# Activation tables loaded by hand, and a weight sum and a key projection moved behind x_dbl

## The chip, the cores and the metric

One Trainium2 chip; the program runs on 8 cores. Core c works on batch c // 2 and on one half of that batch's 512 positions. The metric is the device time of the slowest core in microseconds.

## The reference

Four gated residual steps on x (4 batches, 512 positions, 512 features), in this order:

```python
x = x + tanh(g_xattn[0]) * ssm(ctx_1024, layernorm(x))       # state space model; z = layernorm(x) gates its output
x = x + tanh(g_ffn[0])   * bitnet_ffn(layernorm(x))          # ternary weights, 8 bit rows, Walsh-Hadamard before down
x = x + tanh(g_xattn[1]) * cross_attention(layernorm(x), ctx_1024, positions)   # 32 heads of 16, axial rope
x = x + tanh(g_ffn[1])   * int8_linear(layernorm(x))         # ternary weight, absmax rows
```

The state space model, where the change lies, is cut to this:

```python
u = silu(conv(in_proj_w @ ctx) + conv_b)            # 4 taps
x_dbl = x_proj_w @ u                                # dt_lo (16 rows), B (16), C (16)
delta = softplus(dt_proj_w @ dt_lo + dt_proj_b)
A = -exp(A_log)
state = state * exp(delta * A) + (delta * u) * B    # along the sequence, 16 states
y = (sum over states of state * C + D * u) * silu(z)
```

A ternary weight is clip(round(w / mean|w|), -1, 1): its rounding needs the mean of |w| over the whole weight.

## The kernel before

Each engine has a program of its own, written out by hand, and semaphores join them; nothing reorders an engine's list. The features of the state space model (512) are four tiles of 128 partitions, e = 0 to 3; the sequence lies along the free dimension. All weights are loaded in the order of the list on SP's queue: the scan's context and weights first, then the key weights, the gate weight's first piece, x_all and the rest.

The start. TensorE runs 11 matmuls on zeros (keep_warm, L388), the in-projection (L409), the key projections of tiles 0 and 1 (project, L392), and the x_dbl matmuls, one for each e as soon as its SiLU is there (L419). The third key projection stands ahead of the last of them. Behind x_dbl stand the four dt matmuls (L425) and the fourth key projection. VectorE adds three taps of the convolution to each tile (L1016); ScalarE makes the first tap (last_tap, L752) and the SiLU (activate, L756). ScalarE also sums |w| of the gate weight's first chunk ahead of the last SiLU (sum_chunk, L734), then loads the exp table with an exponential of one column (L777), and copies dt and B, C out of PSUM (L781, L782). On VectorE stand, behind the convolution, the rope of two key tiles (rotate, L1000 to L1003), the remainder r1 of B and C (L1022), the rope of the third tile, the moments of x_all (L975), the relu half of softplus (L1030), the rope of the fourth tile, and then delta = relu + log (L1040) and delta * u (L1042), tile by tile. ScalarE's half of softplus is Abs (L785), Exp (L790) and Ln (L795).

The activation tables. ScalarE holds one set of functions at a time. Here the loads are put in automatically, ahead of each function whose set is not there: for Tanh and Exp, for Sin, for Silu, for Exp (at L777), for Ln (at L795), for Exp again (at L828), for Silu behind the scans (at L836), and for Exp of the softmax (at L923).

The scan stage. There are 64 steps k = 4 n + e, for 16 states n and four tiles e. In each, ScalarE makes the decay exp(delta * A) (L828), the input is delta * u * B, made by VectorE (drive, L1085) or, for nine of the states, by GpSimd (L1396), VectorE scans (L1105), GpSimd multiplies by C (L1388), and TensorE sums the states (L446). ScalarE may be three decays ahead of the scans. Between the steps lies work on the ternary weights, at steps that a table names: on ScalarE "sum" (|w| of a chunk) and "round" (round_chunk, L739), on VectorE "cut" (L1061) and "floor" (L1067). At state TOTAL_AT[w] TensorE adds up the sums of weight w over the partitions, and behind the scan of step 4 * TOTAL_AT[w] VectorE makes the scale (scale_weight, L1054 to L1056), for which the first rounding of w waits. The table is

```python
TOTAL_AT = (2, 8, 14)
GATE_EARLY = 1
spread_work(act_work, "sum", GATE, (1, 4, 6), GATE_EARLY)
spread_work(act_work, "round", GATE, (10, 12, 15, 18))
spread_work(dve_work, "cut", GATE, (15, 17, 19, 22))
spread_work(dve_work, "floor", GATE, (18, 23))
```

A = -exp(A_log) is made in place: ScalarE's Exp right behind the Tanh of the gates (L761), and VectorE's negation ahead of the convolution (L969).

## Time and profile before

| | |
|---|---|
| median of 3 runs | 342.88 us (342.59 to 346.38) |
| the profiled execution | 343.43 us |
| its span (slowest core, 6) | 341.6 us |
| spans of the 8 cores | 337.3 to 341.6 us |
| VectorE busy | 272.6 us (80% of the span) |
| TensorE matmuls busy | 255.0 us (75%) |
| ScalarE busy | 196.3 us (57%), 8 table loads |
| GpSimd busy | 160.8 us (47%) |

A span goes from the first to the last instruction of a core; the time of the execution also holds what lies around it. Times in the rows below are microseconds from the start of a core's span. PE is TensorE, DVE is VectorE, ACT is ScalarE, POOL is GpSimd, SP the engine whose queue issues the DMAs. In a row of a timeline, the bracket is the idle time of the engine before it, and what ended it.

### The profile page before, as it was taken

What the parts mean: (1) busy time and instruction counts of PE and PEld (TensorE: products, weight loads), DVE (VectorE), ACT (ScalarE), POOL (GpSimd) and SP (SyncE); (2) the same over time, 40 slices, a digit from 0 to 9 for tenths busy, and PEclk for the clock granted to TensorE, in tenths of its full rate; (3) what the DMA queues carried; (4) which work ended last, traced back from release to release, by engine and by line L of the source; (5) the groups of instructions that cost most, each with busy time, mean ns of one, the idle gap of its engine ahead of it and who ended that gap; (6) DMA issues with size and microseconds to landing.
All of it is one profiled execution on the core that took longest, in us unless ns stands there. A gap on an engine that the chain in (4) does not pass through costs nothing.

```text
span 341.6 us, 3876 instructions; the slowest of 8 cores (337.3 to 341.6 us)
## 1 busy us (share of the span) xinstructions
PE 255.0 (75%) x1252; PEld 119.6 (35%) x1252; DVE 272.6 (80%) x410; ACT 196.3 (57%) x268; POOL 160.8 (47%) x176
## 2 busy tenths in 40 slices
PE   5988406574647537657797993778987999999995
PEld 2433301120212211222245973753431344445541
DVE  0697799998998999968969799983369888874675
ACT  1766979696874967857933310064351367766411
POOL 0016533999898998999410679300041111111010
PEclk9898755555765855555888997699997699999999
DMA  6999910051670020000004550094312220000001
GB/s 185 312 274 342 283 52 2 12 235 25 220 236 11 0 88 35 1 0 1 0 4 165 95 88 0 5 224 81 123 32 48 53 52 6 3 1 13 5 2 61
DMA packets 12984, 28.83 MB, mean 84 GB/s; under 512 B 2818, under 2 KB 3778, under 8 KB 11842
## 3 DMA queue, kind: packets, MB, share of 16 engines
q1 hardware_dynamic: 12388, 28.48, 29.3%
q8 instruction: 10, 0.16, 0.2%
q0 software_dynamic: 576, 0.10, 0.2%
q14 instruction: 10, 0.08, 0.1%
HBM read 23.16 MB, written 0.52 MB: 69 GB/s over the span
## 4 chain that ended last, share of the span: by engine, by line
PE 33%; DVE 22%; POOL 16%; issue 11%; ACT 10%; DMA 5%; SPq 1%; POOLq 0%; DVEq 0%
POOL shared L1388 7%; PE ps L639 5%; PE ps L673 5%; DMA work<-in_gate 5%; PE ps L619 4%; DVE work L1105 4%; PE ps L527 4%; POOL down L1396 3%; PE ps L446 3%; POOL work L1396 2%; DVE work L1273 2%; PE ps L565 2%; ACT ps L828 2%; PE ps L388 2%; PE ps L425 2%
## 5 line engine op out<-in xcount | busy, mean ns | idle before, releaser
L446 PE MATMUL ps<-shared,ident_ones 128*128 128x512 f32 x64 | 60.8, 1059 | 38.3 <-POOL shared L1388 33.8
L1388 POOL TENSOR_TENSOR shared<-work 128x256 f32<-128x256 f32 x62 | 53.3, 865 | 16.5 <-DVE work L1105 16.3
L1273 DVE TENSOR_REDUCE work<-ps 128x1 f32<-128x512 f32 x64 | 41.7, 685 | 10.2 <-PE ps L619 9.8
L1105 DVE TENSOR_TENSOR_SCAN work<-ps,work 128x512 f32<-128x512 f32 x36 | 43.1, 1209 | 3.4 <-POOL shared L1388 1.9
L828 ACT ACTIVATE ps<-work,packed 128x512 f32<-128x512 f32 x60 | 39.8, 682 | 7.5 <-DVE work L1105 7.3
L923 ACT ACTIVATE work<-ps 128x1024 f32<-128x1024 f32 x32 | 32.7, 1022 | 19.0 <-PE ps L673 18.6
L446 PEld LDWEIGHTS ps<-shared,ident_ones 128*128 128x128 f32 x64 | 15.9, 299 | 67.0 <-POOL shared L1388 58.4
L1452 POOL DMA_DIRECT2D work<-work x16 | 8.1, 508 | 46.1 <-ACT work L908 40.8
L619 PE MATMUL ps<-work 96*128 96x512 bf16 x64 | 27.0, 428 | 2.9 <-DVE work L1273 2.7
L431 PE MATMUL ps<-work,rows_values 96*128 96x512 bf16 (+1 forms) x32 | 13.2, 469 | 20.5 <-DVE work L1085 10.9
L739 ACT ACTIVATE work<-work,packed,wrec 128x2048 f32<-128x2048 f32 x13 | 27.0, 2088 | 2.5 <-DVE wrec L1056 2.5
L388 PE MATMUL ps<-gate 128*128 128x512 bf16 x104 | 25.1, 394 | 2.9 <-ACT work L872 1.7
L1347 POOL TENSOR_SCALAR small<-small 128x1 f32<-128x1 f32 (+1 forms) x7 | 1.3, 190 | 48.7 <-DVE small L981 48.6
L673 PE MATMUL ps<-work 98*128 98x256 bf16 x128 | 24.2, 281 | 0.0
L639 PE MATMUL ps<-work,rows_values 128*32 128x256 f32 x256 | 20.5, 391 | 0.1
L1085 DVE TENSOR_TENSOR work<-ps,work 128x512 f32<-128x512 f32 x28 | 18.7, 670 | 0.7 <-POOL work L1379 0.7
L1357 POOL TENSOR_TENSOR work<-work 128x512 f32<-128x512 f32 x4 | 5.1, 1270 | 28.9 <-DVE work L1003 28.9
L547 PE MATMUL ps<-had,work 128*128 128x128 f32 x64 | 11.5, 363 | 7.9 <-DVE work L1201 7.9
L1105 DVE TENSOR_TENSOR_SCAN work<-ps,down 128x512 f32<-128x512 f32 x12 | 14.4, 1211 | 3.8 <-POOL shared L1388 3.7
L840 ACT ACTIVATE work<-work,small 128x512 f32<-128x512 f32 x6 | 4.9, 813 | 20.6 <-DVE small L986 20.6
L431 PEld LDWEIGHTS ps<-work,rows_values 96*128 96x128 bf16 x32 | 4.3, 140 | 35.3 <-DVE work L1085 14.5
L673 PEld LDWEIGHTS ps<-work 98*128 98x128 bf16 x128 | 10.4, 100 | 16.7 <-issue 12.6
(209 smaller groups left out, 561.4 us busy)
## 6 DMA issues: line engine op xcount, KB each, us to landing
work<-in_gate SPq DMA_DIRECT2D x2, 2048.0 KB, 21.5
work<-in_up SPq DMA_DIRECT2D x2, 2048.0 KB, 20.1
work<-in_down SPq DMA_DIRECT2D x2, 2048.0 KB, 9.5
work<-work SPq DMA_DIRECT2D x48, 64.0 KB, 2.6
work<-work SPq DMA_DIRECT2D x46, 32.0 KB, 2.0
work<-in_ctx_kv SPq DMA_DIRECT2D x2, 512.0 KB, 6.2
work<-in_x_all SPq DMA_DIRECT2D x1, 1024.0 KB, 21.7
work<-in_w_q SPq DMA_DIRECT2D x1, 1024.0 KB, 6.1
```

Of the source, the lines that this page charges most:

```text
L388: mm(ps[:, bank, :], gate16[:, 0, 0:P], gate16[:, 0, 0:512], start=True, stop=True)
L446: mm(ps[:, e // 2, :], ident, pair, start=n == 0, stop=n == DS - 1).then_inc(ysum, 1)
L619: mm(ps[:, n_max % 2, :], qT[0:KROWS, h, t * P:(t + 1) * P], kT[0:KROWS, h, :], start=True, stop=True).then_inc(st_max, 1)
L639: last = mm(ps[row:row + 32, 6, 0:SQ], vx[:, kt, at:at + 32], pt[:, unit % 4, j, :], start=kt == 0, stop=kt == UNITS - 1)
L673: last = mm(ps[:, slot + j // 2, (j % 2) * SQ:(j % 2 + 1) * SQ], kT[0:KROWS + 2, QUAD * q + j, v * P:(v + 1) * P], qT[0:KROWS + 2, QUAD * ...
L739: f(raw_chunk(w, c), raw_chunk(w, c), ACT.Identity, bias=magic, scale=wrec[:, w:w + 1]).then_inc(w_rounded, 1)
L828: f(decay(k), delta[:, e, :], ACT.Exp, scale=a_neg[:, e, n:n + 1]).then_inc(da_ready, 1)
L923: f(pt[:, unit % 4].rearrange("p j c -> p (j c)"), ps[:, 2 + 2 * (unit % 2):4 + 2 * (unit % 2), :].rearrange("p a c -> p (a c)"), ACT.Exp, ...
L1085: tt(dbu[:, i % 3, :], ps[:, 4 + n % 2, :], du[:, e, :], ALU.mult).then_inc(dbu_done, 1)
L1105: v.tensor_tensor_scan(hs[:, k % 3, :], decay(k), step_input, 0.0, ALU.mult, ALU.add).then_inc(scan_done, 1)
L1273: v.tensor_reduce(mx[:, t, h:h + 1], ps[:, n_max % 2, :], AX.X, ALU.max).then_inc(max_done, 1)
L1388: g.tensor_tensor(prod[:, k % NPROD, :], hs[:, k % 3, S - SQ:S], crep[:, n % 2, :], ALU.mult).then_inc(prod_done, 1)
```

## The change

It loads four sets of activation tables by hand, where eight loads stood: one for Tanh, Sin and SiLU at the start, one for Exp and Ln behind the fourth SiLU, one for SiLU behind the scans, and one for Exp ahead of the last weight's sum. The exponential of A moves behind the second load and takes the place of the exponential of one column; its negation on VectorE moves behind the rope of the third key tile. The gate weight's first sum leaves its place ahead of the last SiLU; the four sums now stand at steps 1, 4, 6 and 8, the total at state 3, and the roundings at 13, 14, 16 and 18. The third key projection moves behind the last x_dbl matmul.

```diff
-        TOTAL_AT = (2, 8, 14)
+        TOTAL_AT = (3, 8, 14)
...
-        GATE_EARLY = 1
...
-        spread_work(act_work, "sum", GATE, (1, 4, 6), GATE_EARLY)
-        spread_work(act_work, "round", GATE, (10, 12, 15, 18))
+        spread_work(act_work, "sum", GATE, (1, 4, 6, 8))
+        spread_work(act_work, "round", GATE, (13, 14, 16, 18))
...
             for e in range(ET):
-                if e == ET - 1:
-                    project(2, ctx_kv, w_k, 2, 2, kproj)
                 pe.wait_ge(u_ready, e + 1)
                 last = mm(ps[:, 4, :], w_x[:, e, :], u[:, e, :], start=e == 0, stop=e == ET - 1)
             last.then_inc(xdbl_ready, 1)
+            project(2, ctx_kv, w_k, 2, 2, kproj)
             pe.wait_ge(dtlo_ready, 1)
...
+            nc.scalar.preload_act_table_set("silu_and_others")
             act.wait_ge(packed_loaded, 16)
             f(tg[:], gates, ACT.Tanh).then_inc(set_up, 1)
-            f(a_neg, a_neg, ACT.Exp).then_inc(set_up, 1)
...
             for e in range(ET):
                 if e + 2 < ET:
                     last_tap(e + 2)
-                if e == ET - 1:
-                    for c in range(GATE_EARLY):
-                        sum_chunk(GATE, c)
                 activate(e)
-            f(exp_one, one, ACT.Exp)
+            nc.scalar.preload_act_table_set("natural_log_exp_and_others")
+            f(a_neg, a_neg, ACT.Exp).then_inc(set_up, 1)
...
+            nc.scalar.preload_act_table_set("silu_and_others")
             act.wait_ge(z_loaded, 16)
...
                 move_rows(t)
+            nc.scalar.preload_act_table_set("exp_and_others")
             sum_chunk(FIN, 0)
...
             v.tensor_copy(kq_at, ang2_at).then_inc(ang_ready, 1)
-            dve.wait_ge(set_up, 2)
-            link(ts(a_neg, a_neg, -1.0, None, ALU.mult))
...
-            dve.wait_ge(set_up, 6)
+            dve.wait_ge(set_up, 5)
...
             rotate(2, 0, k_ta, k_tb, 2, kproj, k_roped, k_added)
+            dve.wait_ge(set_up, 6)
+            link(ts(a_neg, a_neg, -1.0, None, ALU.mult))
             dve.wait_ge(x_all_loaded, 16)
```

ScalarE before, from the SiLUs to the logarithms (work is the large buffer, ps the PSUM; packed holds A_log):

```order
L756 ACTIVATE work<-work 128x512 [waits conv_done] x2
L734 ACTIVATE gate,wsum<-work 128x2048 [waits raw_loaded_gate0]
L756 ACTIVATE work<-work 128x512 [waits conv_done]
L777 ACT_TABLE_LOAD
L777 ACTIVATE small<-packed 128x1
L781 ACTIVATE work<-ps 128x512 [waits xdbl_ready]
L782 ACTIVATE work<-ps 32x512
L785 ACTIVATE work<-ps,packed 128x512 [waits dt_ps] x4
L787 ACTIVATE work<-work 32x512 [waits bc_r1]
L790 ACTIVATE work<-work 128x512 [waits sp_abs] x4
L792 ACTIVATE work<-work 32x512 [waits bc_mid]
L795 ACT_TABLE_LOAD
```

The same place now (the lines of the changed file are a few lower: its L753 is L756, its L771 to L777 are L777 to L782, its L790 is L795):

```order
L753 ACTIVATE work<-work 128x512 [waits conv_done] x3
L771 ACT_TABLE_LOAD
L772 ACTIVATE packed<-packed 128x64
L776 ACTIVATE work<-ps 128x512 [waits xdbl_ready]
L777 ACTIVATE work<-ps 32x512
L780 ACTIVATE work<-ps,packed 128x512 [waits dt_ps] x4
L782 ACTIVATE work<-work 32x512 [waits bc_r1]
L785 ACTIVATE work<-work 128x512 [waits sp_abs] x4
L787 ACTIVATE work<-work 32x512 [waits bc_mid]
L790 ACTIVATE work<-work,packed 128x512 [waits a_step] x4
L823 ACTIVATE fin<-work,packed 128x512 [waits delta_ready]
```

The sum (L734) has gone from ahead of the last SiLU, and the load ahead of the logarithms has gone; the exponential of A stands between the remaining load and the copy of dt.

TensorE before, from the x_dbl matmuls (L419) on:

```order
L419 MATMUL ps<-work,shared 128x512 [waits u_ready,wxdt_loaded]
L419 MATMUL ps<-work,shared 128x512 [waits u_ready] x2
L392 MATMUL ps<-work 128x512 x2
L419 MATMUL ps<-work,shared 128x512 [waits u_ready]
L425 MATMUL ps<-work,shared 128x512 [waits dtlo_ready]
```

And now (L415 is x_dbl, L390 the projection, L422 dt):

```order
L415 MATMUL ps<-work,shared 128x512 [waits u_ready,wxdt_loaded]
L415 MATMUL ps<-work,shared 128x512 [waits u_ready] x3
L390 MATMUL ps<-work 128x512 x2
L422 MATMUL ps<-work,shared 128x512 [waits dtlo_ready]
L422 MATMUL ps<-work,shared 128x512 x2
```

The two matmuls of the third key projection have moved from ahead of the last x_dbl matmul to between it and the dt matmuls.

ScalarE before, in the scan stage from the decay of step 10 to that of step 16 (L828 is a decay, L739 a rounding, L802 and L810 copies of C and B):

```order
L828 ACTIVATE ps<-work,packed 128x512 [waits scan_done]
L739 ACTIVATE work<-work,packed,wrec 128x2048 [waits w_scaled]
L828 ACTIVATE ps<-work,packed 128x512 [waits scan_done]
L802 ACTIVATE work<-ps 128x256 [waits prod_done,crep_ready]
L828 ACTIVATE ps<-work,packed 128x512 [waits scan_done]
L739 ACTIVATE work<-work,packed,wrec 128x2048 [waits w_scaled]
L828 ACTIVATE ps<-work,packed 128x512 [waits scan_done]
L810 ACTIVATE fin<-ps 128x512 [waits brep_ready]
L828 ACTIVATE ps<-work,packed 128x512 [waits scan_done] x2
L739 ACTIVATE work<-work,packed,wrec 128x2048 [waits w_scaled]
L802 ACTIVATE work<-ps 128x256 [waits prod_done,crep_ready]
```

And now, from the decays of steps 12 and 13 to the last rounding, behind that of step 18 (L823 is a decay, L736 a rounding):

```order
L823 ACTIVATE ps<-work,packed 128x512 [waits scan_done] x2
L805 ACTIVATE fin<-ps 128x512 [waits brep_ready]
L736 ACTIVATE work<-work,packed,wrec 128x2048 [waits w_scaled]
L823 ACTIVATE ps<-work,packed 128x512 [waits scan_done]
L736 ACTIVATE work<-work,packed,wrec 128x2048 [waits w_scaled]
L823 ACTIVATE ps<-work,packed 128x512 [waits scan_done]
L797 ACTIVATE work<-ps 128x256 [waits prod_done,crep_ready]
L823 ACTIVATE ps<-work,packed 128x512 [waits scan_done]
L736 ACTIVATE work<-work,packed,wrec 128x2048 [waits w_scaled]
L823 ACTIVATE ps<-work,packed 128x512 [waits scan_done] x2
L736 ACTIVATE work<-work,packed,wrec 128x2048 [waits w_scaled]
```

Between the first and the second rounding there were two decays and there is now one; the first rounding has moved from behind the decay of step 10 to behind that of step 13.

## Rows read from the trace of the kernel before

**Rows 1.** Spans of the cores and their mean granted TensorE clock.

```profile
core 5: 341.4 us, clock 0.795
core 6: 341.6 us, clock 0.785
```

**Rows 2.** Timeline of ScalarE, core 6: start us, duration us, engine, line, operation.

```profile
22.59 1.91 ACT L734 ACTIVATE gate<-work 128x2048 bf16<-128x2048 f32 x1 [1.50 <-DMA work<-in_gate]
...
24.50 0.61 ACT L756 ACTIVATE work<-work 128x512 f32<-128x512 f32 x1
...
26.53 0.58 ACT L781 ACTIVATE work<-ps 128x512 f32<-128x512 f32 x1
...
36.54 1.28 ACT L795 ACT_TABLE_LOAD   x1
```

**Rows 3.** Timeline of VectorE, core 6, up to the first scan input.

```profile
13.66 8.99 DVE L1016 SCALAR_TENSOR_TENSOR work<-ps,packed,work 128x511 f32<-128x511 f32 x12 [1.36 <-ACT work L752]
...
27.61 0.68 DVE L1022 TENSOR_TENSOR work<-ps,work 32x512 f32<-32x512 f32 x1 [2.44 <-ACT work L782]
...
38.66 0.69 DVE L1040 TENSOR_TENSOR work<-work 128x512 f32<-128x512 f32 x1 [1.73 <-ACT work L795]
...
45.26 1.29 DVE L1085 TENSOR_TENSOR work<-ps,work 128x512 f32<-128x512 f32 x2 [0.67 <-POOL work L1379]
```

**Rows 4.** Timeline of TensorE, core 5 (a float32 matmul counts as two).

```profile
24.23 1.88 PE L392 MATMUL ps<-work 128*128 128x512 f32 x4
25.94 1.02 PE L419 MATMUL ps<-work,shared 128*128 128x512 f32 x2
27.65 3.70 PE L425 MATMUL ps<-work,shared 128*128 128x512 f32 x8 [0.69 <-ACT work L781]
```

**Rows 5.** Timeline of VectorE, core 5.

```profile
28.10 0.68 DVE L1022 TENSOR_TENSOR work<-ps,work 32x512 f32<-32x512 f32 x1 [3.02 <-ACT work L782]
...
44.83 1.29 DVE L1085 TENSOR_TENSOR work<-ps,work 128x512 f32<-128x512 f32 x2 [0.67 <-POOL work L1379]
```

**Rows 6.** Timeline of TensorE, core 6.

```profile
25.16 1.12 PE L419 MATMUL ps<-work,shared 128*128 128x512 f32 x2 [1.12 <-ACT work L756]
27.16 5.39 PE L425 MATMUL ps<-work,shared 128*128 128x512 f32 x8 [0.88 <-ACT work L781]
```

**Rows 7.** SP's queue, core 6: issue of x_all; then its size, us to landing.

```profile
5.82 0.65 SPq L310 DMA_DIRECT2D work<-in_x_all  x1
...
work<-in_x_all SPq DMA_DIRECT2D x1, 1024.0 KB, 21.7
```

**Rows 8.** A stretch of TensorE, core 6: us, busy, granted clock, DMA share, GB/s.

```profile
28.70:30.40 1.70, 1.70 (x4) 0.50 1.01 405
```

**Rows 9.** Timeline of ScalarE, core 6, scan stage.

```profile
65.78 2.09 ACT L739 ACTIVATE work<-work,packed,wrec 128x2048 f32<-128x2048 f32 x1 [1.46 <-DVE wrec L1056]
67.79 0.67 ACT L828 ACTIVATE ps<-work,packed 128x512 f32<-128x512 f32 x1
```

**Rows 10.** Timeline of VectorE, core 6, steps 8 to 19 of the scan stage.

```profile
65.23 0.13 DVE L1054 TENSOR_REDUCE wmean<-ps 128x1 f32<-128x4 f32 x1
...
65.67 0.69 DVE L1085 TENSOR_TENSOR work<-ps,work 128x512 f32<-128x512 f32 x1
...
72.02 1.22 DVE L1105 TENSOR_TENSOR_SCAN work<-ps,work 128x512 f32<-128x512 f32 x1 [0.59 <-ACT ps L828]
...
78.97 1.22 DVE L1105 TENSOR_TENSOR_SCAN work<-ps,down 128x512 f32<-128x512 f32 x1 [0.81 <-POOL shared L1388]
80.11 1.73 DVE L1061 TENSOR_SCALAR gate<-work 128x2048 bf16<-128x2048 f32 x1
...
85.95 1.20 DVE L1061 TENSOR_SCALAR gate<-work 128x2048 bf16<-128x2048 f32 x1
```

**Rows 11.** Timeline of GpSimd, core 6: its product of step 20.

```profile
88.96 0.72 POOL L1388 TENSOR_TENSOR shared<-work 128x256 f32<-128x256 f32 x1 [1.22 <-DVE work L1105]
```

**Rows 12.** Busy us of PE, PEld, DVE, ACT, POOL, then clock, DMA; core 6.

```profile
64.00:76.00 12.00, 8.17 (x13) 2.74 (x13) 11.34 (x15) 10.54 (x13) 12.00 (x14) 0.50 0.47 175
```

More of the change, by code:

```diff
@@ L250, in gated_layers @@
         fmax, fmaxc, frec, fscale, fout = (cols(TQ) for _ in range(5))
-        cw, cwf, uw, exp_one = cols(1), cols(1), cols(1), cols(1)
+        cw, cwf, uw = cols(1), cols(1), cols(1)
         pack = {}
```

## The prediction

> **What bounds the kernel now.** First I read the spans core by core, because the time is that of the last core [rows 1]. Cores 5 and 6 end at 341.4 and 341.6 us, the other six well ahead of them, so only a gain that these two share, or a loss that all share, reaches the time. Next I read the timelines of ScalarE and VectorE up to the first scan of the state space model, where most of the change lies. On core 6 ScalarE sat idle 1.50 us for a piece of the gate weights, summed that piece from 22.59, and so began the fourth SiLU only at 24.50, though the convolution behind it had ended on VectorE at 13.66 + 8.99 = 22.65 [rows 2, 3]. The copy of dt, on which VectorE's next work hangs, came at 26.53 [rows 2]. VectorE then idled 1.73 us more before its first delta at 38.66, for the logarithm that follows the table load of 36.54, and made the first scan input at 45.26 [rows 2, 3].
>
> Core 5 shows other limits. Its last x_dbl matmul began at 25.94 because TensorE was still at the third key projection, begun at 24.23 [rows 4]. From the remainder r1 to the first scan input it took 44.83 - 28.10 = 16.73 us [rows 5]; core 6 took 45.26 - 27.61 = 17.65 for the same list, so about 0.92 of it was the wait for the logarithm. Hence 16.73 is VectorE's own pace (with GpSimd beside it), and a faster ScalarE cannot shorten it. Last I read the scan stage from step 8 on. VectorE has two small waits in the stretch that the rounding touches, 0.59 us for ScalarE before the scan of step 13 and 0.81 for GpSimd before that of step 17, and at step 20 GpSimd waits 1.22 for VectorE [rows 10, 11]. So a delay of VectorE at step 20 goes on to the end.
>
> **The start, core 6.** The sum goes, and the fourth SiLU starts when the convolution ends: 22.69 instead of 24.50, 1.81 earlier. The load of the exp table behind it becomes a load of another set of the same length (1.28, as at 36.54 [rows 2]). The exponential of A, 64 columns, takes the place of that of one column, some 0.04 longer by my estimate from the spacing of such rows, so the copy of dt comes 1.77 earlier, at 24.76. TensorE is ready for it: its last x_dbl matmul began 0.66 behind the SiLU and took 1.12 [rows 6], so x_dbl ends at 22.69 + 0.66 + 1.12 = 24.47. r1 comes at 27.61 - 1.77 = 25.84. The moved projection now runs behind x_dbl, at 1.88 as on core 5 [rows 4], until 26.35, and is just in time for the third rotation at 25.84 + 0.61 = 26.45. VectorE's negation of A, with the wait for its own end, adds 0.25 behind that rotation, an estimate from the scale's three such linked instructions (65.23 to 65.67, 0.44 [rows 10]): queued behind it are the moments and all that leads to the scan. The first scan input comes at 25.84 + 16.73 + 0.25 = 42.82, which is 2.44 earlier.
>
> Two covers have to hold for that. The moments of x_all start at 27.96 and x_all lands at 5.82 + 21.7 = 27.5 [rows 7], 0.4 to spare. And the logarithm must not be late. The projection holds up the dt matmuls, which start at 26.35 instead of 27.16, a gain of only 0.81; with the table load of 36.54 gone, the logarithm, which followed the load at 36.54 + 1.28 = 37.82, starts at 37.82 - 0.81 - 1.28 = 35.73 if TensorE is as slow as it was. It was slow: the dt matmuls took 5.39 us, with a granted clock of 0.50 (the 1.2 GHz level) in the middle, after two pauses; on core 5 the same took 3.70 [rows 4, 6, 8]. In the new order there is one pause instead of two, so I take the fast case, 35.73 - (5.39 - 3.70) = 34.04, and with the 0.84 from there to the delta (37.82 to 38.66) 34.88. VectorE gets to its delta at 38.66 - 1.73 - 1.77 + 0.25 = 35.41, so it isn't late. In the slow case it is late by 35.73 + 0.84 - 35.41 = 1.16, and core 6 gains 1.28.
>
> **The start, core 5.** The x_dbl matmul moves up by 25.94 - 24.23 = 1.71, and the copy of dt with it. The projection ends at 24.23 + 1.02 + 1.88 = 27.13; r1 ends at 28.10 - 1.71 + 0.61 = 27.00, so the rotation waits 0.13. With 0.25 for the negation the gain is 1.33. The other cores gain about as much and do not decide.
>
> **The other loads.** The sine and first SiLU loads lay under waits for VectorE and TensorE: nothing. The exp load behind the logarithms lay ahead of a decay that was needed only by the first scan behind 45.26: nothing. The SiLU load behind the scans stays where it was. The last exp load was inside ScalarE's wait for the first scores; it now stands ahead of the sum of the last weight, behind which ScalarE waits for the queries anyway: nothing, and 1.28 if that cover were gone. No DMA moves, on SP's queue or GpSimd's.
>
> **The scan stage.** The fourth sum of the gate weights now stands at step 8, its total at step 12, and the four roundings at 13, 14, 16 and 18 instead of 10, 12, 15 and 18. The sum costs nothing: ScalarE is two decays ahead of VectorE there. The roundings are closer together, and the first waits for the scale behind the scan of step 12. Let the scan of step 13 start at 0, directly behind the scale; it holds VectorE 1.14 (78.97 to 80.11 [rows 10]). The rounding starts at 0.11 (65.67 to 65.78 [rows 9, 10]), is out of the way 2.01 later (65.78 to 67.79), and the decay of step 14 behind it takes 0.67 [rows 9]: ready at 2.79. VectorE waits 2.79 - 1.14 = 1.65. The second rounding and the decay of step 15 take 2.68 more, to 5.47; the scan of step 14 ended at 2.79 + 1.14 = 3.93: a wait of 1.54. Behind that the decays are ahead again, two scans to a rounding. New waits 3.19, old ones 0.59 + 0.81 = 1.40: VectorE is 1.79 later by step 20.
>
> Against that stands what the two cuts gain if they miss GpSimd. The cut at step 17 took 1.73 beside GpSimd, and the one at step 19 took 1.20 [rows 10], a difference of 0.53. I let one of the two earlier cuts go free, which makes the loss 1.3. Its ends are 0.8 below nothing (old wait for GpSimd gone and all else covered) and 2.3 (no relief, one more collision of 0.53). The Trainium skill, "SBUF — State Buffer", section "Who interferes with whom", says that whichever of the two engines starts first holds the shared port pair for its whole instruction while the other blocks. By that rule both cuts meet GpSimd again, whose queue is full here, the loss would be 1.8, and the time, in the way of the sum below, 343.2.
>
> **The sum.** Core 5: 341.4 - 1.33 + 1.3 = 341.4. Core 6: 341.6 - 2.44 + 1.3 = 340.5. The last core ends 0.2 earlier than before. The profiled execution took 343.43, 1.83 more than its span; it becomes 343.2. It lay 0.55 above the median of the runs, 342.88, so the median becomes 342.7: what the start gives, the roundings take back.
>
> **The rivals.**
> - GpSimd paces the steps 8 to 16 and covers the new waits, so the scan stage loses nothing. For it: from 64 to 76 us GpSimd was busy 12.00 of 12, VectorE 11.34 [rows 12], so there GpSimd sets the pace. Against it: at step 20 GpSimd waited 1.22 for VectorE [rows 11], so the slack is used up by then. Then core 5 ends at 340.1, core 6 at 339.2, and the time is 1.5 below now: 341.4.
> - Slower: TensorE's clock falls in its new pause before the last x_dbl matmul. The pause is 1 us on core 6, and before, the clock fell there behind two such pauses [rows 6, 8]. It decides from the point where the moved projection runs at 1.2 GHz too: then that takes 2 x 1.88 = 3.76 and the dt matmuls, from 24.47 + 3.76 = 28.23 on, 2 x 3.70 = 7.40, and the logarithm comes at 35.73 + 1.88 + 2.01 = 39.62, the delta at 40.46 instead of 38.66, 1.80 later. With the scan stage's 1.3 this is 3.1 later: 346.0. Against it: core 5 had a like pause behind x_dbl and kept its 3.70. The Trainium skill, "TensorE: Matmul & The Clock Gate", "Part 1: The HAM clock gate", says that the throttled state is the default and activity lifts it; by that rule the change, which leaves out one pause, makes the fall less likely.
> - The change might not do what it says. The built order shows four loads where eight stood, so I give this no chance of its own.
>
> **How the numbers follow.** The forecast has 0.55, with a range of its own from 341.6 to 343.8; the covered scan stage 0.27; the slow clock 0.10; the rest, 0.08, lies near 340.5, where both starts gain 2.4 and the roundings cost nothing. The range of 8 in 10 goes from 340.8 to 344.4: it takes in the covered case and the upper end of the roundings (2.3 for 1.3, so 343.7, and some 0.5 that runs differ by), and leaves out most of the slow clock and the rest. Two per cent, about what a measurement of this kernel can tell from no change, is 6.9 us. No case reaches it on either side: 0.02 each, 0.96 within.
>
> **What would show it right or wrong.** Right: the fourth SiLU directly behind the convolution; the copy of dt 1.4 to 1.8 earlier; the distance from r1 to the first scan input about 17.0 on every core; waits of VectorE for ScalarE of about 1.7 and 1.5 before the scans of steps 14 and 15; the cut of step 19 about 1.3 further behind the first scan input than now (85.95 - 45.26 = 40.7). Wrong: no such waits or an unchanged 40.7, a granted clock below 0.8 between the fourth SiLU and the last dt matmul, or the last core gaining over 2 us.

## The result, and the profile after

The change made the kernel slower by 0.8%: 345.7 us median (343.9 to 346.9) against 342.9 beside it, a ratio of 1.0079 with a 95% interval of 1.0060 to 1.0098. Forecast were 342.7 and a range of 340.8 to 344.4; the time lies above it. The profiled execution took 345.2 us. Runs in which the cores of one die had a lower granted clock are left out, which leaves one run each of e1, e2, e4 and e12; for these the text goes by distances inside the trace (for e1, e2 and e4 the trace of a left-out run), which agree to some 0.05 us between the cores at either clock.

The spans now, to be held against [rows 1]; cores 2 and 6 are last, and core 5 has dropped to 340.5:

```profile
core 2: 343.3 us, clock 0.768
...
core 6: 343.4 us, clock 0.782
```

The start first, core 6 (ScalarE, then VectorE: start us, duration us, engine, line, operation; in brackets the idle time before it). They answer to [rows 2, 3]:

```profile
22.16 0.63 ACT L753 ACTIVATE work<-work 128x512 f32<-128x512 f32 x1 [1.59 <-DVE work L1011]
22.81 1.28 ACT L771 ACT_TABLE_LOAD   x1
24.10 0.26 ACT L772 ACTIVATE packed<-packed 128x64 f32<-128x64 f32 x1
24.27 0.58 ACT L776 ACTIVATE work<-ps 128x512 f32<-128x512 f32 x1
```

```profile
25.34 0.68 DVE L1017 TENSOR_TENSOR work<-ps,work 32x512 f32<-32x512 f32 x1 [0.70 <-ACT work L777]
...
27.21 0.20 DVE L1020 TENSOR_SCALAR packed<-packed 128x64 f32<-128x64 f32 x1
...
42.32 1.29 DVE L1082 TENSOR_TENSOR work<-ps,work 128x512 f32<-128x512 f32 x2 [0.67 <-POOL work L1376]
```

The fourth SiLU waits for the convolution and no longer for the sum; r1 comes at 25.34 instead of 27.61, and 16.98 us later stands the first scan input, 2.94 us earlier than before. Of these, 0.53 is a convolution that began earlier (at 13.13; before 13.66 [rows 3]). Core 5 has its first scan input at 42.18 (44.83 before), and cores 4 and 7 have theirs 0.97 and 0.56 us earlier. Core 0, at 43.72, came later than before (42.66), and its TensorE shows why: the moved projection (L390) and the dt matmuls (L422) stand in the order forecast, but took 2.27 and 4.38 us instead of the 1.88 and 3.60 of core 6, at a granted clock of 0.81 through the whole stretch, between the two levels of 1.2 GHz (0.50) and 2.4 GHz (1.00) (in the second fence: us, busy us of PE, PEld, DVE, ACT, POOL with counts, granted clock, DMA share, GB/s).

```profile
24.93 2.27 PE L390 MATMUL ps<-work 128*128 128x512 f32 x4
27.03 4.38 PE L422 MATMUL ps<-work,shared 128*128 128x512 f32 x8
```

```profile
25.00:31.50 6.50, 6.50 (x14) 2.83 (x13) 5.47 (x12) 3.35 (x8) 6.50 (x7) 0.81 0.97 272
```

Cores 1 to 3 show the same 0.81 and the same lengths in this stretch. In the other fifteen profiles of this study the stretch was at 1.00 on 115 of 120 cores, so cores 0 to 3 of this profile do not show what the change gives. The mean over the eight cores of a profile separates better: the first scan input came at 43.0 to 43.9 us in the three profiles with the old start (before, e2, e10) and at 41.9 to 42.9 in the eight with the changed one (after, e1, e1_again, e3, e4, e8, e9, e13). By these the start gives about 1.1 us.

Now the scan stage, core 6, steps 12 to 18: VectorE (answers to [rows 10]), GpSimd beside it, ScalarE, and the stretch of [rows 12]. Before them stand the cut of step 15 and GpSimd beside it in the kernel before, core 6.

```profile
75.39 1.64 DVE L1061 TENSOR_SCALAR gate<-work 128x2048 bf16<-128x2048 f32 x1
```

```profile
75.21 0.73 POOL L1388 TENSOR_TENSOR shared<-work 128x256 f32<-128x256 f32 x1
75.89 2.26 POOL L1396 TENSOR_TENSOR down<-fin,work 128x512 f32<-128x512 f32 x1
```

And now:

```profile
67.94 0.13 DVE L1051 TENSOR_REDUCE wmean<-ps 128x1 f32<-128x4 f32 x1
...
71.25 1.22 DVE L1102 TENSOR_TENSOR_SCAN work<-ps,shared 128x512 f32<-128x512 f32 x1 [1.63 <-ACT ps L823]
73.85 1.22 DVE L1102 TENSOR_TENSOR_SCAN work<-ps,fin 128x512 f32<-128x512 f32 x1 [1.37 <-ACT ps L823]
74.99 4.12 DVE L1058 TENSOR_SCALAR gate<-work 128x2048 bf16<-128x2048 f32 x1
79.04 2.32 DVE L1102 TENSOR_TENSOR_SCAN work<-ps,down 128x512 f32<-128x512 f32 x2
81.29 1.19 DVE L1058 TENSOR_SCALAR gate<-work 128x2048 bf16<-128x2048 f32 x1
```

```profile
74.86 1.26 POOL L1393 TENSOR_TENSOR work<-fin,work 128x512 f32<-128x512 f32 x1
76.08 0.72 POOL L1385 TENSOR_TENSOR shared<-work 128x256 f32<-128x256 f32 x1
76.77 1.26 POOL L1393 TENSOR_TENSOR work<-fin,work 128x512 f32<-128x512 f32 x1
80.33 0.73 POOL L1385 TENSOR_TENSOR shared<-work 128x256 f32<-128x256 f32 x1 [2.30 <-DVE work L1102]
```

```profile
68.49 2.09 ACT L736 ACTIVATE work<-work,packed,wrec 128x2048 f32<-128x2048 f32 x1 [1.46 <-DVE wrec L1053]
70.50 0.67 ACT L823 ACTIVATE ps<-work,packed 128x512 f32<-128x512 f32 x1
71.11 2.08 ACT L736 ACTIVATE work<-work,packed,wrec 128x2048 f32<-128x2048 f32 x1
```

```profile
64.00:76.00 12.00, 8.18 (x12) 2.63 (x11) 8.93 (x12) 9.68 (x11) 12.00 (x13) 0.50 0.57 175
```

The two waits behind the roundings are there, 1.63 and 1.37. New is the cut of step 15: 4.12 us (before 1.64) for an operation that takes 1.19 where it stands alone. From 74.99 until GpSimd's last instruction ends at 76.77 + 1.26 = 78.03, it shows as busy; only 74.99 + 4.12 - 78.03 = 1.1 of it, the length of a cut, lies behind that end. GpSimd's three instructions run one directly behind another, at 1.26, 0.72 and 1.26 as in the rest of its full stretch. Then GpSimd waits 2.30 for VectorE.

Measured from a core's first scan input, so that the start drops out, the same scans begin so (core 6; the other cores within 0.08):

| scan of step | 13 | 14 | 15 | 16 | 17 | 18 | 20 | 63 |
|---|---|---|---|---|---|---|---|---|
| before | 26.76 | 27.90 | 29.02 | 31.69 | 33.71 | 36.50 | 42.41 | 121.80 |
| after | 26.08 | 28.93 | 31.53 | 36.72 | 37.85 | 40.08 | 45.78 | 125.14 |
| later by | -0.68 | 1.03 | 2.51 | 5.03 | 4.14 | 3.58 | 3.37 | 3.34 |

Up to the scan of step 15 the waits cost 2.51 net. The long cut adds 2.52. Then 0.89 comes back (before, VectorE waited 0.81 for GpSimd ahead of the scan of step 17 [rows 10]), 0.56, mostly because the cut of step 17 takes 1.19 instead of 1.73, and 0.21 more to step 20. What is left stays to the end of the stage. (This is an account of when, not of what caused it: e4 shows that the first two are one loss.)

In the mean of the eight cores the start came 0.84 earlier, the stage took 3.38 longer, what lies behind it 0.08 longer, and the span grew from 338.7 to 341.4 us. Core 6, the last to end both times, gained 2.94 in the start, lost 3.34 in the stage and 1.37 behind it: 1.8 in all, as the profiled execution (343.43 to 345.2). What lies behind the stage took 172.1 to 174.8 us on the eight cores before and 172.2 to 175.9 now, so it decides which core is last as much as the start does: core 0, with the latest first scan input, ended at 341.1.

### The profile page after: what moved, and what is told of

Its sections match the earlier page's. It is cut to its first block, busy times and chain, and to the rows that moved or that the text cites. A ratio compares the mean times of both kernels' runs of the same rounds, so it can differ in the third digit from the quotient of the medians.

```text
span 343.4 us, 3871 instructions; the slowest of 8 cores (339.5 to 343.4 us)
## 1 busy us (share of the span) xinstructions
PE 255.9 (75%) x1252; PEld 120.8 (35%) x1252; DVE 275.4 (80%) x410; ACT 191.7 (56%) x263; POOL 160.0 (47%) x176
## 4 chain that ended last, share of the span: by engine, by line
PE 34%; DVE 26%; POOL 18%; issue 13%; ACT 5%; DMA 2%; POOLq 0%; SPq 0%; DVEq 0%
POOL shared L1385 9%; PE ps L636 5%; PE ps L670 5%; PE ps L616 4%; PE ps L524 4%; POOL down L1393 3%; PE ps L443 3%; DVE work L1102 3%; DVE work L1011 3%; DVE work L1270 2%; DMA packed<-in_packed 2%; PE ps L562 2%; POOL work L1393 2%; DVE small L970 2%; PE ps L386 2%
## 5 line engine op out<-in xcount | busy, mean ns | idle before, releaser
L1385 POOL TENSOR_TENSOR shared<-work 128x256 f32<-128x256 f32 x62 | 54.2, 877 | 21.0 <-DVE work L1102 20.8
L823 ACT ACTIVATE ps<-work,packed 128x512 f32<-128x512 f32 x60 | 39.9, 681 | 10.6 <-DVE work L1102 10.3
L736 ACT ACTIVATE work<-work,packed,wrec 128x2048 f32<-128x2048 f32 x13 | 27.0, 2087 | 2.4 <-DVE wrec L1053 2.4
L386 PE MATMUL ps<-gate 128*128 128x512 bf16 x104 | 25.2, 396 | 2.9 <-ACT work L868 1.7
L670 PE MATMUL ps<-work 98*128 98x256 bf16 x128 | 24.9, 288 | 0.0
```

Of the source, the lines that this page charges most:

```text
L386: mm(ps[:, bank, :], gate16[:, 0, 0:P], gate16[:, 0, 0:512], start=True, stop=True)
L670: last = mm(ps[:, slot + j // 2, (j % 2) * SQ:(j % 2 + 1) * SQ], kT[0:KROWS + 2, QUAD * q + j, v * P:(v + 1) * P], qT[0:KROWS + 2, QUAD * ...
L736: f(raw_chunk(w, c), raw_chunk(w, c), ACT.Identity, bias=magic, scale=wrec[:, w:w + 1]).then_inc(w_rounded, 1)
L823: f(decay(k), delta[:, e, :], ACT.Exp, scale=a_neg[:, e, n:n + 1]).then_inc(da_ready, 1)
L1385: g.tensor_tensor(prod[:, k % NPROD, :], hs[:, k % 3, S - SQ:S], crep[:, n % 2, :], ALU.mult).then_inc(prod_done, 1)
```

## The experiments

The distance to the scan of step 20 or 28 separates the scan stage from the start, and stands with each.

**e1: the old roundings back.**

```diff
-TOTAL_AT = (3, 8, 14)
+TOTAL_AT = (2, 8, 14)
-spread_work(act_work, "sum", GATE, (1, 4, 6, 8))
-spread_work(act_work, "round", GATE, (13, 14, 16, 18))
+spread_work(act_work, "sum", GATE, (1, 4, 6, 7))
+spread_work(act_work, "round", GATE, (10, 12, 15, 18))
```

> The changed kernel with the old places of the gate weight's total, last sum and roundings (state 2, step 7, steps 10, 12, 15, 18); tables, exponential of A and key projection as changed. Theory, that the whole loss lies in the four roundings and what their waits do to the cut of step 15: that cut takes about 1.6 us again instead of 4.1, from the first scan input to the scan of step 20 it is 42.4 (changed kernel 45.8, before 42.4), to the scan of step 63 121.8 (125.2), and the time is 345.7 - 3.4 = 342.3 us, at or a little under the kernel before (342.9). Rival, that the loss comes from the tables or from what the start moved: 45 or more to step 20 and 345 us. Second rival, that the start's gain is lost anyway behind the stage: distances as in the theory, but time 342.9.

Measured: 42.4 to the scan of step 20 and 121.8 to that of step 63 on all cores, the cut 1.62 to 1.67; one run, 340.5. The scan stage's loss lies in the table of work steps alone. A second measurement of the same kernel, with an interval:

> The changed kernel with the old places of total, last sum and roundings, as in the first run of it, which had no interval. From 42.4 to the scan of step 20 and the start of the changed kernel: 342.0 us, 0.995 to 1.000 of the kernel before; and 0.2 us more than with the negation ahead of r1. Rival, that the start's gain is lost behind the scan stage: 1.000 to 1.003.

Ratio 0.998 (0.995 to 1.001): no slower than before, and not shown faster. Its latest first scan input was 44.44, on a core whose r1 came at 27.45, so the spread of a single core's start is about as large as the gain of the change in it. Seven cores show 42.4, but core 6 shows 45.79 with the old table: there the cut of step 15 took 6.69 us (below, under what was not expected).

**e2: the new roundings in the kernel before.**

```diff
-TOTAL_AT = (2, 8, 14)
+TOTAL_AT = (3, 8, 14)
-spread_work(act_work, "round", GATE, (10, 12, 15, 18))
+spread_work(act_work, "round", GATE, (13, 14, 16, 18))
```

> The kernel before with only the new places of the total (state 3) and the roundings (13, 14, 16, 18); the automatic tables and the rest stay. Theory, that the roundings alone make the loss: waits of 1.6 and 1.4 us ahead of the scans of steps 14 and 15, a cut of about 4.1 us at step 15, 45.8 from the first scan input to the scan of step 20 and 342.9 + 3.4 = 346.3 us. Rival, that it takes the hand-loaded tables as well (another order on ScalarE at the stage's start): 42.4 and 342.9 us.

Measured: 45.77 to 45.80 to the scan of step 20 on all eight cores, 345.3 in the one run. The hand-loaded tables are not needed for the loss: the theory holds.

**e3: the cuts moved away.**

```diff
-spread_work(dve_work, "cut", GATE, (15, 17, 19, 22))
-spread_work(dve_work, "floor", GATE, (18, 23))
+spread_work(dve_work, "cut", GATE, (17, 18, 19, 22))
+spread_work(dve_work, "floor", GATE, (19, 23))
```

> The changed kernel with the gate weight's cuts at steps 17, 18, 19, 22 instead of 15, 17, 19, 22 and its floors at 19 and 23: no cut stands where GpSimd runs three instructions back to back. Theory, that the cut is held up by GpSimd until that engine runs dry: no cut over 1.8 us, about 2.5 us given back, 43.3 from the first scan input to the scan of step 20, 343.3 us. Rival, that the waits for ScalarE's roundings set the pace and the long cut only fills time in which VectorE would have waited: a wait of about 2.5 us comes up ahead of a scan between steps 15 and 18, 45.8 and 345.7 us. Second rival, that any scheme of cut there is held up by whatever GpSimd runs at the time: the cut of step 17 takes the 4 us.

VectorE, core 1:

```profile
78.50 1.22 DVE L1102 TENSOR_TENSOR_SCAN work<-ps,down 128x512 f32<-128x512 f32 x1 [1.14 <-issue]
79.64 1.34 DVE L1058 TENSOR_SCALAR gate<-work 128x2048 bf16<-128x2048 f32 x1
...
86.00 1.74 DVE L1064 TENSOR_SCALAR gate<-gate 128x4096 bf16<-128x4096 bf16 x1
```

No cut is long, but a wait of 1.14 came up ahead of the scan of step 17, and 44.77 lay to the scan of step 20: 1.0 of the 3.4 came back, where the theory wanted 2.5 and the rival nothing. Ratio to before 1.0009 (0.9971 to 1.0047). The account closes: the hold's 2.93 (4.12 - 1.19) went; against it stand the wait of 1.14 for the decay of step 17 (the bracket names no releaser; the decay stood behind the third rounding and began at 77.74), which a cut of 1.2 at step 15 would have filled, 0.55 on the floor (1.74 for 1.19) and 0.15 on the first cut, in sum 1.09 back for 1.0 measured. The hold is gone, as the theory has it; that a cut put elsewhere leaves a wait open was missed.

**e4: the second rounding one step later**, at 15 instead of 14.

```diff
-spread_work(act_work, "round", GATE, (13, 14, 16, 18))
+spread_work(act_work, "round", GATE, (13, 15, 16, 18))
```

> The changed kernel with the second rounding at step 15 instead of 14; roundings at 13, 15, 16, 18. Theory, that two roundings close together empty the lead of the decays, VectorE then waits twice, GpSimd gets ahead of it and holds the cut: with one rounding a step later the wait of 1.4 us ahead of the scan of step 15 goes or shrinks, the cut of step 15 meets at most one instruction of GpSimd (under 2.5 us), and 1.5 to 3 us come back: 43 to 44.3 to the scan of step 20, 343 to 344.3 us. Rival, that ScalarE sets the pace: the second wait only moves ahead of the scan of step 16, 45.8 and 345.7 us.

VectorE and GpSimd, core 1:

```profile
73.06 5.60 DVE L1058 TENSOR_SCALAR gate<-work 128x2048 bf16<-128x2048 f32 x1
78.58 2.32 DVE L1102 TENSOR_TENSOR_SCAN work<-ps,down 128x512 f32<-128x512 f32 x2
```

```profile
72.47 1.28 POOL L1393 TENSOR_TENSOR down<-fin,work 128x512 f32<-128x512 f32 x1
73.70 0.74 POOL L1385 TENSOR_TENSOR shared<-work 128x256 f32<-128x256 f32 x1
74.38 1.28 POOL L1393 TENSOR_TENSOR work<-fin,work 128x512 f32<-128x512 f32 x1
75.61 0.74 POOL L1385 TENSOR_TENSOR shared<-work 128x256 f32<-128x256 f32 x1
76.29 1.28 POOL L1393 TENSOR_TENSOR work<-fin,work 128x512 f32<-128x512 f32 x1
79.86 0.72 POOL L1385 TENSOR_TENSOR shared<-work 128x256 f32<-128x256 f32 x1 [2.29 <-DVE work L1102]
```

The clearest row of the study. The wait ahead of the scan of step 15 went, so the cut came 1.46 earlier (30.07 instead of 31.53 for the scan ahead of it), and it ended where it had: 36.70 to the next scan and 45.77 to the scan of step 20, on this core 36.71 and 45.77 in the changed kernel. It took 5.60 and got in when GpSimd had nothing ready, past five instructions (the running one counted). My expectation that it would meet one instruction at most was wrong, and so was the rival's wait ahead of step 16; the 1.46 went into the hold. GpSimd's last ready instruction ended 35.70 us behind the first scan input here (77.57 - 41.87), 35.71 in the changed kernel (78.03 - 42.32, core 6), and 35.73 on core 6 of e1_again, which had neither new wait; the scan of step 20 then stands at 45.77, 45.78 and 45.79. So where this cut is held, the end of GpSimd's list sets the loss, and VectorE's new waits add nothing to it.

**e8: the first cut one step later.**

```diff
-spread_work(dve_work, "cut", GATE, (15, 17, 19, 22))
+spread_work(dve_work, "cut", GATE, (16, 17, 19, 22))
```

> The changed kernel with the gate weight's first cut at step 16 instead of 15, cuts at 16, 17, 19, 22. Theory, that a cut issued in this stretch is held until GpSimd runs dry (75.96 to 79.2 us of the span where no cut stands at 15): it takes about 3 us, but covers the wait of 1.1 us ahead of the scan of step 17, and 44.5 to 45 lies from the first scan input to the scan of step 20 (changed kernel 45.8); 344.8 us. Rival, that the cut gets in at the next end of an instruction of GpSimd, as the later ones do: under 2 us, 43.5, and 343.4 us.

Held again, 3.70, until GpSimd had nothing ready; 45.36 to the scan of step 20 (0.4 more than the theory's upper end), ratio 1.0035 (1.0007 to 1.0062).

**e9: GpSimd's scan inputs moved.** GpSimd makes those of state 5 instead of state 4, so it has none to make beside steps 12 to 15.

```diff
-POOL_STATES = (3, 4, 6, 7, 9, 10, 12, 13, 14)
+POOL_STATES = (3, 5, 6, 7, 9, 10, 12, 13, 14)
```

> The changed kernel with the scan inputs of state 5 instead of state 4 made by GpSimd, so that beside steps 12 to 15 GpSimd makes no inputs, and has them beside steps 16 to 19. Theory, that the cut of step 15 is held by GpSimd's instructions in a row: with products alone there, which wait for scans, it takes under 2 us; the waits ahead of steps 14 and 15 stay (1.6, 1.4); VectorE makes four inputs more up to step 20 and four fewer behind it, so that 57 to 58 lies from the first scan input to the scan of step 28 (changed kernel 59.6, before 56.2). Rival, that something else than GpSimd holds that cut (ScalarE's roundings beside it): it takes over 3.5 us again and 59 or more lies to the scan of step 28.

VectorE and GpSimd, core 1:

```profile
74.12 1.20 DVE L1058 TENSOR_SCALAR gate<-work 128x2048 bf16<-128x2048 f32 x1
```

```profile
71.68 0.73 POOL L1385 TENSOR_TENSOR shared<-work 128x256 f32<-128x256 f32 x1 [0.81 <-DVE work L1102]
74.28 1.63 POOL L1385 TENSOR_TENSOR shared<-work 128x256 f32<-128x256 f32 x1 [1.87 <-DVE work L1102]
```

The same cut at the same step behind the same roundings takes 1.20, and now GpSimd's product is the longer one: GpSimd's row of instructions is what holds the cut. The wait ahead of step 14 stayed (1.62), the one ahead of step 15 shrank to 0.79 where 1.4 was expected. 58.6 lay to the scan of step 28, 1.0 under the changed kernel (theory 57 to 58): the cuts of steps 17 and 19, now beside the inputs of state 5, took 1.49 and 1.83 instead of 1.19. Ratio 1.0016 (0.9994 to 1.0037).

**e10: an earlier cut in the kernel before.**

```diff
-spread_work(dve_work, "cut", GATE, (15, 17, 19, 22))
+spread_work(dve_work, "cut", GATE, (13, 17, 19, 22))
```

> The kernel before with the gate weight's first cut at step 13 instead of 15. One theory, that any cut is held as long as GpSimd has instructions ready in a row: it takes 5 us or more, VectorE's scans stop until GpSimd has caught up, and 44 or more lies from the first scan input to the scan of step 20. The other, that the cut is held only where GpSimd is less than two products behind the scans, as in the changed kernel, and gets in at the next end of an instruction where it is further behind, as at step 15 of the kernel before: 1.3 to 2.0 us, 42.4 to the scan of step 20 and 342.9 us.

VectorE and GpSimd, core 1:

```profile
71.94 1.27 DVE L1061 TENSOR_SCALAR gate<-work 128x2048 bf16<-128x2048 f32 x1
```

```profile
70.85 1.28 POOL L1396 TENSOR_TENSOR fin<-work 128x512 f32<-128x512 f32 x1
72.08 1.72 POOL L1388 TENSOR_TENSOR shared<-work 128x256 f32<-128x256 f32 x1
```

GpSimd's list was full here too, and yet the cut got in at the next end of one of its instructions: 42.38, ratio 0.9998 (0.9961 to 1.0034). So "any cut in a full stretch is held" is false. The other theory, by how far GpSimd is behind, fits this run but not e1_again.

**e11: the moved sum kept, the roundings two steps apart.**

```diff
-spread_work(act_work, "round", GATE, (13, 14, 16, 18))
-spread_work(dve_work, "cut", GATE, (15, 17, 19, 22))
-spread_work(dve_work, "floor", GATE, (18, 23))
+spread_work(act_work, "round", GATE, (14, 16, 18, 21))
+spread_work(dve_work, "cut", GATE, (17, 19, 21, 23))
+spread_work(dve_work, "floor", GATE, (20, 24))
```

> The changed kernel with the negation of A ahead of r1, its sums at 1, 4, 6, 8 and its total at state 3 kept, but roundings at 14, 16, 18, 21, cuts at 17, 19, 21, 23 and floors at 20 and 24. Theory, that the loss is in two roundings within two steps right behind the scale and a cut in GpSimd's full stretch: with the roundings two steps apart each wait is under 1 us, no cut takes over 2 us, and the scan of step 28 starts 56.2 to 57.5 behind the first scan input (changed kernel 59.6, before 56.2); 341.8 to 343 us. Rival, that ScalarE has no room for four roundings between steps 13 and 21 wherever they stand: 58.5 or more and 344.5 us.

The negation of A stood ahead of r1, as in e7 below. The waits shrank as expected (0.51, 0.64 and 0.85), and 42.64 lay to the scan of step 20, but the cut of step 17 was held for 4.14 to 4.31, and 58.9 lay to that of step 28; ratio 1.0008 (0.9973 to 1.0042). ScalarE had room for the roundings; VectorE had none for its cut. The rival's number came, for a reason that it did not name.

**e13: the first cut in another form**, two tensors and a constant, with a tile of ones in SBUF as the second.

```diff
-ts(gate, raw, -MAGIC, 1.0, ALU.add, ALU.min)
+stt(gate, raw, -MAGIC, ones, ALU.add, ALU.min)
```

> The changed kernel with the gate weight's first cut, at step 15, as one operation on two tensors and a constant (minimum with a tile of ones) instead of one tensor and two constants; same data, same place. Theory, that what GpSimd holds up is the form (as scans and drives of two tensors stand beside GpSimd in every profile at 1.2 and 0.66 us): the cut takes 2.0 to 2.4 us, by no more than its own work, GpSimd's instructions beside it stay at 1.3 and 0.7, and 43.8 to 44.5 lies from the first scan input to the scan of step 20 (changed kernel 45.8), with 344 us. Rival, that the place is held whatever the form: over 3.5 us again, 45.8 or more and 345.7 us.

VectorE, core 1:

```profile
75.02 5.18 DVE L1060 SCALAR_TENSOR_TENSOR gate<-work,ident_ones 128x2048 bf16<-128x2048 f32 x1
```

Held as well: of its 5.18, 2.15 lie behind the end of GpSimd's last instruction (78.05), where the old form had 1.1, and 46.84 lay to the scan of step 20, later than in the changed kernel by that difference; ratio 1.0066 (1.0031 to 1.0101). My theory fell. What I had overlooked is that scans and drives in that stretch read one operand out of PSUM (work<-ps,...), and this form both out of SBUF. The Trainium skill, "SBUF — State Buffer", "Who interferes with whom", says that an instruction of VectorE with two inputs in SBUF also contends with one of GpSimd that reads SBUF; by that rule this form was no way out, and the trace agrees (held for 3.0 of 5.18).

**e5: the tables alone.** The kernel before with the four hand-made loads (one is shown) and the moved exponential and negation; sum, projection and roundings as before.

```diff
+nc.scalar.preload_act_table_set("natural_log_exp_and_others")
+f(a_neg, a_neg, ACT.Exp).then_inc(set_up, 1)
-f(exp_one, one, ACT.Exp)
```

> The kernel before with the four hand-loaded tables, the exponential of A behind the second load and its negation behind the third rope; the first sum, the third key projection, the total and the roundings stay where they were. Theory, that VectorE paces the end of the start and the loads of ScalarE lie beside it: r1 to the first scan input 17.0 us against 16.7 before (the negation), no start earlier than before on cores that wait for nothing, 42.4 from the first scan input to the scan of step 20, 342.9 us within 0.4. Rival, that each load saved gives its 1.28 us at the start: r1 to the first scan input 15.4 or less and 341.5 us.

Ratio 0.999 (0.996 to 1.002); r1 to the first scan input 16.95 to 17.23, 42.4 to the scan of step 20. Four table loads of 1.28 us fewer are worth nothing that can be seen, as forecast.

**e6: the key projection left ahead of the last x_dbl matmul**, with the old roundings and the sum moved.

```diff
 for e in range(ET):
+    if e == ET - 1: project(2, ctx_kv, w_k, 2, 2, kproj)
     pe.wait_ge(u_ready, e + 1)
-project(2, ctx_kv, w_k, 2, 2, kproj)
```

> The changed kernel with the old places of total, last sum and roundings, and the third key projection left ahead of the last x_dbl matmul. Theory, that the start's gain is half the moved projection (two matmuls ahead of x_dbl, with the clock that stands there 1 to 2.3 us together, as far as the last SiLU is there by then): dt and r1 come later by that on the cores where TensorE is last, VectorE's wait for r1 is 1.5 to 2.4 us again where it is 0.70 with the projection moved, and the latest first scan input lies 0.5 to 1.5 us later than without this edit (43.1), at 43.6 to 44.6; 342.5 us. Rival, that the gain is the weight sum's alone: VectorE waits 0.7 us for r1 and 43.1 stays.

TensorE, core 6, then VectorE:

```profile
24.78 1.88 PE L390 MATMUL ps<-work 128*128 128x512 f32 x4
26.50 1.02 PE L417 MATMUL ps<-work,shared 128*128 128x512 f32 x2
```

```profile
28.65 0.68 DVE L1018 TENSOR_TENSOR work<-ps,work 32x512 f32<-32x512 f32 x1 [3.02 <-ACT work L778]
```

r1 came at 25.7 to 28.7 us, 27.0 in the mean of the eight cores; before it was 26.5, in e1_again 25.4, in the changed kernel 25.2. The latest first input is 45.85, ratio 1.0044 (0.998 to 1.011). Without the moved projection the moved sum gives nothing that can be seen (the four profiles with the old sum and projection, before, e2, e5 and e10, have means of 26.2 to 27.2): on core 6 TensorE was at the projection until 26.50, long after the SiLU that it no longer waits for. The effect is larger than the theory's range (three cores waited 3.0). The projection moved without the sum was not tried; before, the last x_dbl matmul of core 6 waited 1.12 us for the SiLU behind the sum [rows 6], so on that core I would not expect it to help alone.

**e7: the negation of A ahead of r1**, with the old roundings: the version that the runs point to.

```diff
+dve.wait_ge(set_up, 6)
+link(ts(a_neg, a_neg, -1.0, None, ALU.mult))
 dve.wait_ge(bc_hi, 1)
 tt(r1bc, ...)
 rotate(2, ...)
-dve.wait_ge(set_up, 6)
-link(ts(a_neg, a_neg, -1.0, None, ALU.mult))
```

> The changed kernel with the old places of total, last sum and roundings, and with the negation of A ahead of r1, where VectorE has an idle stretch. Theory: r1 to the first scan input 16.7 us (changed kernel 17.0), latest first scan input 43.4 or earlier (before 45.3), 42.4 from there to the scan of step 20, 341.5 us, 0.2 to 0.6% under the kernel before. Rival, that the start's gain on two cores doesn't reach the end because other cores are last by then: 342.6 to 342.9 us.

VectorE, core 6:

```profile
24.55 0.23 DVE L1017 TENSOR_SCALAR packed<-packed 128x64 f32<-128x64 f32 x1
25.40 0.68 DVE L1019 TENSOR_TENSOR work<-ps,work 32x512 f32<-32x512 f32 x1 [0.62 <-ACT work L777]
```

The negation lies in VectorE's idle time; r1 to the first scan input 16.73 (17.23 on core 5), latest first input 42.86, 42.4 to the scan of step 20. Ratio to before 0.9956 (0.9925 to 0.9987): faster by 0.4% than the kernel before, and by the two ratios 0.9956 / 1.0079 = 0.988 of the changed one.

**e12: e7 with GpSimd's inputs of e9.**

```diff
-POOL_STATES = (3, 4, 6, 7, 9, 10, 12, 13, 14)
+POOL_STATES = (3, 5, 6, 7, 9, 10, 12, 13, 14)
```

> The changed kernel with old places of total, last sum and roundings, the negation of A ahead of r1, and the scan inputs of state 5 instead of state 4 made by GpSimd. Theory, that GpSimd then waits for scans between steps 12 and 15 and cannot hold the cut: the cut of step 15 takes under 1.5 us on all cores, and 55.7 to 57 lies from the first scan input to the scan of step 28 (before 56.2), with 341 to 342.5 us. Rival, that the same two cuts are now held beside steps 16 to 19, where GpSimd has the inputs of state 5: a cut over 3 us at step 17 or 19 and 58 or more.

The cut of step 15 takes 1.20 and no other cut or floor of the gate weight over 1.84, on all cores; 56.7 lies to the scan of step 28, as the theory has it, 0.4 more than before. One run, 340.75: whether it beats e7 stays open.

## Why the prediction was wrong

- **The start, core 6 and core 5: right in mechanism.** The SiLU stood directly behind the convolution, r1 to the first scan input took 16.98 (forecast 17.0), the dt matmuls 3.60 (the fast case), and cores 6 and 5 had their first inputs at 42.32 and 42.18 (forecast 42.82 and 43.50), core 6 with the help of a convolution 0.53 earlier. "About 17.0 on every core" held on cores 4 to 6; on the others it took 17.4 to 17.6. "The other cores gain about as much" was too much: cores 4 and 7 gained 0.97 and 0.56, and by the means of all profiles the start gives about 1.1, where the sum took 1.5 from it for the last core (341.6 to 340.1). And core 6's gain was booked to the sum, which e6 shows is worth nothing that can be seen without the projection.
- **The clock rival did not come:** no core of this profile was at the 1.2 GHz level in the moved projection and the dt matmuls. The 0.81 of cores 0 to 3 was not foreseen; as the other profiles do not have it there, it says nothing for this rival.
- **The other loads: right.** Nothing that can be seen, by e5 (0.996 to 1.002).
- **The new waits: right in size.** 1.63 + 1.37 = 3.00 for 3.19, and the old 1.40 went. That they are the loss was wrong: by e4 they add nothing where the cut is held.
- **The step that failed is the relief of the cuts:** "I let one of the two earlier cuts go free", -0.53, with one more collision of 0.53 as its worst end. The cut of step 17 did go free (0.56 came back). The cut of step 15 lost 2.52: e2 shows that the roundings alone bring this about, e1 and e1_again that it is rare with the old ones (1 core of 16), and e9 that it goes when GpSimd has no inputs to make there. The bound was drawn from rows in which a cut waits for the one instruction of GpSimd that runs; the runs show that it can wait for all that GpSimd has ready. In place of -0.53 stands 2.52 - 0.56 = +1.96, and the stage lost 3.37 for 1.3, so the cut of step 19 came 3.4 us further behind the first scan input instead of 1.3. By an estimate from the same rows, with a cut of 1.19 at step 15 the stage would have lost 3.37 - 2.93 = 0.4.
- **The sum.** The forecast median is 3.0 off. The stage makes 2.1 of it and the smaller gain of the start some 0.4; the last 0.5 is not accounted for (the interval of the ratio puts the loss between 2.1 and 3.4 us). In the profiled execution the last core ended 2.0 later than forecast (343.4 for 341.4), but that this equals the stage's miss is luck: the forecast had core 5 last, which ended at 340.5, and core 6, forecast at 340.5, lost 1.37 behind the stage, where the forecast has nothing.
- **The rival of the covering GpSimd had the right engine with the wrong sign.** GpSimd's full stretch was read as cover for VectorE's waits. In the changed kernel VectorE waited and GpSimd then held its cut. That the waits bring the hold about is not shown: core 6 of e1_again was held without them. The Trainium skill, "SBUF — State Buffer", "Who interferes with whom", has whoever starts first hold the pair for its whole instruction; the holds past three and five instructions are longer than that, and the 343.2 that I worked out from it was too low as well.

What remains open: when GpSimd gives way. e9 shows that its list causes the hold and e13 that another form of VectorE's with both inputs in SBUF is held alike, but neither how far GpSimd is behind (e1_again against e10), nor the kind of its running instruction (held in e8 behind a product, in e4 behind an input), nor the time since that began (with the old roundings 0.14 to 0.20 us on all 48 cores, on the two that were held 0.16 and 0.17) tells the two outcomes apart.

## What to carry to other kernels

Price an edit that shifts an engine's work by what the engine next to it does meanwhile: it can bring a VectorE operation from SBUF to SBUF into a stretch where it is held until GpSimd has nothing ready, and then its bound is that whole list, not one instruction. Time saved on VectorE ahead of such a hold goes into the hold (1.46 us in e4). Fewer table loads are worth only those on the path; here they were worth nothing that could be seen, and the weight sum gave nothing without the move of two matmuls. Work out a last-core gain for all cores, with the spread of what lies behind the stage (172 to 176 us here), and measure a stage from its own first instruction: that took the start's spread (1.5 us and more) out of every run here.

## What the runs showed of the hardware that was not expected

The hold has two outcomes for one and the same code. With the old roundings (before, e1, e1_again, e5, e6, e7) the cut of step 15 took 1.6 us on 46 of 48 profiled cores, and over 6.6 on the other two; with the cut in the changed order (after, e2, e4, e8, e11, e13) the first cut was held on 48 of 48. In e1_again, core 5 and then core 6, each first VectorE and then GpSimd:

```profile
71.57 1.64 DVE L1058 TENSOR_SCALAR gate<-work 128x2048 bf16<-128x2048 f32 x1
```

```profile
71.38 0.74 POOL L1385 TENSOR_TENSOR shared<-work 128x256 f32<-128x256 f32 x1
72.07 2.26 POOL L1393 TENSOR_TENSOR down<-fin,work 128x512 f32<-128x512 f32 x1
```

```profile
73.31 6.69 DVE L1058 TENSOR_SCALAR gate<-work 128x2048 bf16<-128x2048 f32 x1
```

```profile
73.15 0.72 POOL L1385 TENSOR_TENSOR shared<-work 128x256 f32<-128x256 f32 x1
73.84 1.25 POOL L1393 TENSOR_TENSOR down<-fin,work 128x512 f32<-128x512 f32 x1
...
77.66 1.25 POOL L1393 TENSOR_TENSOR work<-fin,work 128x512 f32<-128x512 f32 x1
```

On both cores the cut was issued in the same product of GpSimd, 0.19 and 0.16 us behind its start. On core 5 it got in behind that product and GpSimd's next instruction waited (2.26 for 1.27); on core 6 six instructions of GpSimd went ahead of it (the running one counted), at their usual lengths, and the scan of step 20 came 3.4 us later. The other held core, core 4 of e6, was the last of its profile to end (343.5 us, the next 342.0). By an estimate from these rows a core that draws the second outcome in the kernel before would be some 3 us late; whether that makes the upper end of its runs (346.4) was not tried.
